# Degree sums of a graph's adjacency chunks: a tree of twelve adds against one strided reduction

**Trace summary.** How to read it: one execution, slowest core, us unless ns; L and a number is a source line. 1 busy time by engine, 2 the same in 40 slices (tenths; PEclk the granted TensorE clock), 3 DMA queues, 4 the chain that set the end, 5 groups by cost and what they waited for, 6 DMA issues and landing times.

```text
span 4667.6 us, 40909 instructions
## 1 busy us (share of the span) xinstructions
PE 2965.4 (64%) x11896; PEld 2016.9 (43%) x11896; DVE 1984.9 (43%) x3683; ACT 666.4 (14%) x1739; POOL 2392.1 (51%) x2459
## 2 busy tenths in 40 slices
PE   3126659699467777777735666666667666666665
PEld 2115544355355655555532433334333333344333
DVE  7227757565577777777755111111111111111111
ACT  1013330100033333333312000000001000000000
POOL 3000000000177777777610777777774677777776
PEclk7658879899788888888867555555556555555555
DMA  3134457166266666556504222222224322222222
GB/s 110 84 132 203 192 225 301 75 261 260 76 172 166 164 173 166 165 167 169 153 3 120 53 53 53 53 53 52 53 53 109 81 53 53 53 52 53 53 53 57
DMA packets 300331, 533.63 MB, mean 114 GB/s; under 512 B 68120, under 2 KB 239498, under 8 KB 294498
## 3 DMA queue, kind: packets, MB, share of 16 engines
q1 hardware_dynamic: 222330, 369.05, 22.4%
q0 software_dynamic: 77792, 161.98, 14.2%
HBM read 414.06 MB, written 129.95 MB: 117 GB/s over the span
## 4 chain that ended last, share of the span: by engine, by line
PE 37%; DMA 26%; DVE 14%; issue 9%; POOL 6%; ACT 4%; another core or an unknown queue 3%; SPq 0%; ACTq 0%; DVEq 0%; POOLq 0%
DMA edge_buffers<-rel_t,relidx 24%; PE sums L710 9%; PE sums L554 8%; POOL edge_buffers L526 6%; PE sums L1033 4%; PE sums L1008 3%; PE sums L1005 3%; PE sums L631 3%; DVE round_buffers L1117 2%; PE sums L627 2%; PE sums L1288 2%; DVE round_buffers L1080 1%; DVE segment_inverse L1129 1%; ACT adj_window L658 1%
## 5 line engine op out<-in xcount | busy, mean ns | idle before, releaser
L526 POOL DMA_INDIRECT edge_buffers<-rel_t,relidx x1612 | 1531.2, 950 | 695.3 <-PE sums L554 434.3
L554 PE MATMUL sums<-edge_buffers 128*128 128x128 f32 x3224 | 1265.3, 498 | 762.5 <-DMA edge_buffers<-rel_t,relidx 757.1
L554 PEld LDWEIGHTS sums<-edge_buffers 128*128 128x128 f32 x3224 | 807.0, 312 | 1221.9 <-issue 1221.7
L958 POOL DMA_INDIRECT round_buffers<-xs_t,srcs x806 | 804.7, 998 | 612.8 <-DMA xd_t<-ones 352.1
L537 DVE TENSOR_SCALAR edge_buffers<-iota,rel 128x128 f32<-128x128 f32 x1612 | 333.9, 298 | 1649.0 <-PE sums L554 1639.2
L710 PE MATMUL sums<-adj_chunk,H 128*128 128x448 f32 x1050 | 398.2, 541 | 24.4 <-DMA adj_chunk<-adj 22.3
L842 POOL IOTA trio<- 128x806 int32 x1 | 0.8, 805 | 787.8 <-DVE H L493 787.8
L1005 PE MATMUL sums<-round_buffers,ident 128*128 128x408 f32 x620 | 284.4, 544 | 56.5 <-DVE piece_flags L1149 36.5
L1008 PEld LDWEIGHTS sums<-round_buffers 128*128 128x128 f32 x1612 | 281.7, 227 | 88.0 <-issue 78.4
L710 PEld LDWEIGHTS sums<-adj_chunk,H 128*128 128x128 f32 x1050 | 200.0, 191 | 220.1 <-issue 196.2
L579 ACT ACTIVATE trio<-sums,c_L_b 128x896 f32<-128x896 f32 x2 | 2.0, 1007 | 2043.5 <-PE sums L510 2043.5
(11 more groups left out here) (264 smaller groups left out, 2575.4 us busy)
## 6 DMA issues: line engine op xcount, KB each, us to landing
adj_chunk<-adj SPq DMA_DIRECT2D x19, 5600.0 KB, 16.1
adj<-adj_window SPq DMA_DIRECT2D x21, 3850.0 KB, 11.1
round_buffers<-xd_t SPq DMA_DIRECT2D x806, 68.0 KB
round_buffers<-rel_tile SPq DMA_DIRECT2D x62, 832.0 KB, 4.7
edge_buffers<-rel_t,relidx POOLq DMA_INDIRECT x1612, 2.5
rel_t<-edge_buffers SPq DMA_DIRECT2D x50, 512.0 KB, 5.3
seg_e<-seg_tile SPq DMA_DIRECT2D x8, 1612.0 KB
round_buffers<-xs_t,srcs POOLq DMA_INDIRECT x806
```

Of the source, the lines that this page charges most:

```text
L526: nc.gpsimd.indirect_dma_start(slot(t), None, table[:, :], bass.IndirectOffsetOnAxis(ap=index[:, t:t + 1], axis=0)).then_inc(slot_sem(t), 16)
L554: nc.tensor.matmul(sums[:, bass.ds(place[k], P)], slot(t), round_hots(i)[:, k, :], start=False, stop=False).then_inc(summed_n, 1)
L958: nc.gpsimd.indirect_dma_start(rows[r % RING][:, k * RW:(k + 1) * RW], None, xs_t[:, :], bass.IndirectOffsetOnAxis(ap=srcs[:, t:t + 1], ax ...
```

**Starting point.**

- median of three runs: 4671.73 us (4668.86 to 4673.62)
- profiled execution, its own time: 4668.86 us
- span of its profile: 4667.6 us
- PE busy: 2965.4 us (64%)
- DVE (VectorE) busy: 1984.9 us (43%)
- ACT (ScalarE) busy: 666.4 us (14%)
- POOL (GpSimd) busy: 2392.1 us (51%)

**Computes.**

```python
edge_index = jnp.stack([src, dst])
h = jnp.maximum(_layernorm(x, axis=-1), 0.0)
x = x + _L0_gnn_ref(h, edge_index, ...)   # aggr = segment_sum(h[src], dst); h' = aggr @ W_rel + b_rel + h @ W_root; batch norm; relu
h = jnp.maximum(_layernorm(x, axis=-1), 0.0)
x = x + _L1_gnn_ref(h, ..., src, dst)     # below
h = jnp.maximum(_layernorm(x, axis=-1), 0.0)
x = x + _L2_gnn_ref(h, edge_index, ...)   # attention over the edges
h = jnp.maximum(_layernorm(x, axis=-1), 0.0)
x = x + _L3_gnn_ref(h, ..., edge_index, edge_type_8)

def _L1_gnn_ref(x, W_self0, W_neigh0, b0, W_self1, W_neigh1, b1, edge_src, edge_dst):
    deg = jax.ops.segment_sum(jnp.ones(edge_dst.shape, dtype=x.dtype), edge_dst, num_segments=N)
    inv_deg = (1.0 / jnp.maximum(deg, 1.0))[:, None]
    def sage_conv(h, W_self, W_neigh, b):
        agg = jax.ops.segment_sum(h[edge_src], edge_dst, num_segments=N) * inv_deg
        return h @ W_self.T + agg @ W_neigh.T + b
    ...
```

**Modification.** The twelve adds of a chunk (six for each half of its blocks, through the scratch `part`) are replaced by one `tensor_reduce` over the 25 values of `h`, for the whole chunk. It reads the same tile with `h` innermost. The element that it reads next lies 4 floats (16 bytes) behind, since the 4 destinations of a block are stored side by side.

```diff
-        part = B1T[:, 0:CHUNK // 2 * 12 * WD].rearrange("p (b h w) -> p b h w", h=12, w=WD)
-
         def degrees(c, b):
             V.after(s_held[b].now())
-            for lo in (0, CHUNK // 2):
-                hv = held[b][:, lo:lo + CHUNK // 2, :, :]
-                V.did(V.after().tensor_tensor(part, hv[:, :, 0:12, :], hv[:, :, 12:24, :], ALU.add))
-                V.did(V.after().tensor_tensor(part[:, :, 0:6], part[:, :, 0:6], part[:, :, 6:12], ALU.add))
-                V.did(V.after().tensor_tensor(part[:, :, 0:3], part[:, :, 0:3], part[:, :, 3:6], ALU.add))
-                for j in (1, 2):
-                    V.did(V.after().tensor_tensor(part[:, :, 0], part[:, :, 0], part[:, :, j], ALU.add))
-                m = V.did(V.after().tensor_tensor(dsum[:, lo:lo + CHUNK // 2, :], part[:, :, 0], hv[:, :, 24, :], ALU.add))
+            m = V.did(nc.vector.tensor_reduce(dsum[:, :, :], held[b][:, :, :, :].rearrange("p b h w -> p b w h"), AX.X, ALU.add))
             T.need(m, V.now())
             t = T.did(nc.tensor.matmul(pb[2][:, 0:DST], ones[:, :], dsum[:, :, :].rearrange("p b w -> p (b w)"),
                                        start=True, stop=True))
```

**Effect.** The edit cost 0.77% of the run time.

| | before | after |
|---|---|---|
| median, on the same chip | 4670.3 us (4668.74 to 4673.62) | 4706.41 us (4704.9 to 4708.69) |
| ratio | | 1.0077 (95% interval 1.0059 to 1.0094) |
| span of the profile | 4667.6 us | 4710.3 us |
| DVE (VectorE) busy | 1984.9 us | 2033.3 us |

The change costs 36 us. The execution behind the profile after the change took 4711.64 us itself, 5 us over the median, so the two spans lie further apart than the medians do. L710, the 25 adjacency matmuls, stays.

What follows compares the result with a forecast made beforehand. TensorE was taken to bound the seven chunks at 19.54 us each, with VectorE's work in its shadow. The 1.7 us saved per chunk lay off the path, so the sum was 0 us: 4671 us, range 4662 to 4690.

Steps and rivals of the forecast that it cites:

- the strided reduction: In each of seven chunks, one reduction of 11,200 elements replaces twelve adds: 11.8 us, 1.7 us less, all off the path.
- the price of the wide steps: Reading 16 bytes apart on VectorE was taken to carry no penalty: 1.04 ns per further element, as in measured reductions.
- a copy of 84 floats 76 bytes apart: The kernel's only wide-step VectorE read, 227 ns beside 233 ns for an 84-element operation, taken to speak for no penalty.
- The rule that the forecast put second: Skill's cacheline note: a penalty when each access meets a new 16-byte line, making the reduction slower; slower by over 0.2%: 0.24.
- TensorE bounds the stretch: In the seven chunks, 18.79 us of adjacency matmuls plus 0.75 us for the ones matmul make 19.54 us per chunk.
- from about 14.8 us on: The length past which a chunk's reduction on VectorE begins to cost time.
- what exceeds the shadow is paid in six chunks: If VectorE sets the period, about 28 us instead of 19.54, six such periods and 3 us in the first chunk.
- The forecast's slower case: Doubled element price: reduction 23 us, VectorE period about 28 us, some 54 us added, 4726 us; slower by over 0.2%: 0.24.
- The handover from the sums to the maximum: Between chunks, 1.2 us of handover added to the reduction's 23 us and 3.75 us in the slower period of about 28 us.

**Why the prediction was wrong.**

**What was forecast.** No change, 4671 us (4662 to 4690): the strided reduction was put at 11.8 us, short enough to hide under TensorE's matmuls. Measured: 4706.41 us against 4670.3, 36 us slower, beyond the range.

**The main cause.** The reduction reads each element 16 bytes behind the last, which costs 1.78 ns per element instead of 1.06. It took 19.98 us per chunk, and only about 14.9 us fit behind TensorE: a chunk period of 19.54 us, less 3.65 us for the maximum and the reciprocal (750.61 to 754.26) and less 1.0 us of handover (the ones matmul of 0.75 us and 0.24 us around it). So from the second chunk on VectorE set the period, 25.58 us on average instead of 19.54. The stretch from the first ones matmul to the last grew from 117.3 to 152.8 us, and these 35.5 us are nearly the whole loss. With nothing altered but the order of reading, so that each sum ran over 25 neighbours, the reduction took 11.82 us and the kernel 4672.36 us, the time of before (ratio 1.0003, 0.9993 to 1.0013).

**The step that failed: the price of the wide steps.** The forecast put the strided reduction at 11.8 us by the price of packed reductions; it took 19.98. As a sign that wide steps cost nothing it had a copy of 84 floats 76 bytes apart, 227 ns, because another 84-element operation, a subtraction, took 233 ns. The comparison was with the wrong operation, and the row was too short to show much. With the other engines idle, a packed copy of 84 floats takes 192 ns and the one with steps of 76 bytes 225 ns; for 2,800 floats it is 1.62 us packed and 2.65 us with steps of 16 bytes, while an add of the same size takes 3.08 us packed and 5.12 us wide. The copy that looked normal was already paying: packed, it runs at nearly twice the rate of an add. The Trainium skill states that too, on the page "VectorE: DVE Perf Modes" in the table of perf-mode tiers: a float32 copy from SBUF may reach the 2x mode, `tensor_tensor` and `tensor_reduce` stay at 1x. The traces agree for packed data: 0.58 ns per element for the copy of 2,800 floats, 1.10 for the add and 1.06 for the reduction of 11,200.

**The rule that the forecast put second.** The forecast named a page of the Trainium skill, "SBUF — State Buffer", whose note on cachelines wants at least two accesses to each 16-byte line, and gave the slower kernel a chance of 0.24. The runs agree with it for VectorE reading float32: steps of 4 and 8 bytes, two or more elements in a line, cost 11.82 us for 11,200 elements; steps of 16, 28 and 32 bytes, one element in a line, cost 19.84, 19.90 and 20.11 us. No step between 8 and 16 bytes was tried, so the runs place the limit between the two and do not show the line itself.

**What was right.** TensorE bounds the stretch at 19.54 us a chunk as long as the sums fit; a packed reduction of this size was put at 11.8 us and measured 11.82; a reduction was said to cost time only from about 14.8 us on, and the traces give 14.9; and what exceeds the shadow is paid in six chunks. With half of the blocks summed each way, 16.84 us of sums gave a period of 21.71 us and a kernel 14.4 us slower, 1.0034 (1.0021 to 1.0046). The forecast's slower case had this mechanism. It doubled the element price, without a row for that, and came to 4726 us; the reduction in the chunks became dearer by a factor of 1.69 only.

**A smaller term.** The handover from the sums to the maximum was put at 1.2 us. It was 2.1 us at four of the five handovers between the chunks (748.53, the end of the reduction, to 750.61) and 1.4 us at the other. The ones matmul took 1.84 us in these four where it had taken 0.75. TensorE had idled for 5.08 us before the first of them, and the granted clock was 0.50 during each. In the run that summed half of the blocks each way, the ones matmul took 1.00 us after a wait of 1.93 us, at a granted clock of 1.00. So 0.25 us of the extra 1.09 us comes with the wait even at the full clock, why is not shown, and 0.84 us with the lower clock. Over the stage that makes about 3.6 us for the clock (4 x 0.84 and 0.19 at the fifth), and 1.1 us more for the two matmuls right behind the last chunk, which ran at 0.50: together an estimated 4.7 us of the 36. The rest is the length of the reduction and the waits that come with it.

**What to carry to other kernels.**

Before an operation that steps through memory is costed by its element count, ask how far apart its elements lie. Here, on VectorE in float32, steps of 8 bytes cost a reduction nothing, and steps of 16 bytes or more made it 1.6 to 1.7 times as long (the copy and the add too, at 16 bytes); a row used as evidence must be compared with its own packed twin, not with another operation. Work in the shadow of another engine has a size that fits, here 14.9 us in a period of 19.54: shorter work gained nothing there (11.82 us in place of 13.5 left the kernel's time as it was), and longer work costs its excess in every round.

**What the runs showed of the hardware.**

- A float32 reduction of 128 x 11,200 elements took 11.82 us with steps of 4 or 8 bytes, 19.84 us with 16, 19.90 us with 28, 20.11 us with 32, and 18.86 and 18.87 us with 64 and 256. Steps wider than 32 bytes are not worse but slightly better; why was not tried. Each of these was timed once.
- A copy pays less than an add for the wide step: 1.03 us more for 2,800 elements (0.37 ns each), against 2.04 us (0.73 ns each) for an add whose two inputs both step wide. In proportion the two pay alike, 1.64 and 1.66 times the packed time.
- With TensorE reading the same tile and the loads filling the other buffer the reduction took 19.98 us, and 19.84 us with both idle: 0.7% for contention.
- TensorE's granted clock was 0.50 in a matmul that came after 5.08 us of idling, and it stayed at 1.00 over a period in which TensorE idled for 1.93 us.
